# Last mixer: silu from a sigmoid and a multiply, and the gate's wide product in a later stage

**Profiler page.** The page is one execution under the profiler, slowest core; times in us unless marked ns, Lnnn a source line. Parts: engine busy times, 40 slices in busy tenths (PEclk is TensorE's granted clock), DMA queues, the critical chain, the costliest instruction groups (busy, mean ns, idle before and its releaser), DMA issues.

```text
span 365.3 us, 7859 instructions; the slowest of 8 cores (346.2 to 365.3 us)
## 1 busy us (share of the span) xinstructions
PE 327.6 (90%) x3212; PEld 220.5 (60%) x3228; DVE 196.4 (54%) x598; ACT 151.5 (41%) x262; POOL 15.4 (4%) x34
## 2 busy tenths in 40 slices
PE   7789989999989998999899878999899789997983
PEld 4577854645636555899665546455435677684462
DVE  4567886245165545111355463754585595874533
ACT  4453432543622353544424545315226575331432
POOL 3001100000000003000000000000002100010100
PEclk9998888888888888888899999999999899999998
DMA  7999997000000000000000000000000000000000
GB/s 176 305 333 327 308 344 234 2 2 0 2 0 3 2 2 0 0 3 0 0 2 2 2 1 0 2 2 2 0 2 2 4 2 2 2 4 2 2 0 14
DMA packets 2307, 19.07 MB, mean 52 GB/s; under 512 B 224, under 2 KB 992, under 8 KB 1376
## 3 DMA queue, kind: packets, MB, share of 16 engines
q1 hardware_dynamic: 2272, 18.58, 16.3%
HBM read 18.45 MB, written 0.13 MB: 51 GB/s over the span
## 4 chain that ended last, share of the span: by engine, by line
PE 73%; DVE 18%; issue 3%; ACT 3%; DMA 1%; DVEq 0%; ACTq 0%; SPq 0%
PE PS L309 10%; PE PS L1367 6%; PE PS L1346 6%; PE PS L1127 5%; PE PS L1093 4%; PE PS L1137 3%; PE PS L1017 2%; PE PS L782 2%; PE PS L783 2%; PE PS L1105 2%; PE PS L1725 2%; DVE turned L1237 2%; PE PS L1154 2%; PE PS L768 2%; DVE stats L411 2%
## 5 line engine op out<-in xcount | busy, mean ns | idle before, releaser
L309 PE MATMUL PS<-masks 128*128 128x512 bf16 x230 | 62.8, 401 | 6.3 <-DVE mv L414 1.6
L309 PEld LDWEIGHTS PS<-masks 128*128 128x128 bf16 x245 | 22.6, 103 | 35.7 <-issue 9.9
L1223 ACT ACTIVATE big<-PS 128x1536 f32<-128x1536 f32 (+4 forms) x25 | 26.8, 1091 | 36.3 <-PE PS L1127 36.3
L159 ACT ACT_TABLE_LOAD x32 | 41.1, 1283 | 1.3 <-PEq L2440 0.7
L1093 PE MATMUL PS<-masks 128*128 128x256 bf16 (+1 forms) x128 | 25.9, 301 | 2.5 <-DVE qk L1241 0.8
L1237 DVE TENSOR_REDUCE turned<-PS 128x4 f32<-128x512 f32 (+2 forms) x24 | 20.3, 887 | 10.7 <-PE PS L1105 10.7
L1401 ACT ACTIVATE big<-PS,w_l_attend 128x256 f32<-128x256 f32 x32 | 14.4, 477 | 14.5 <-PE PS L1367 13.5
L1093 PEld LDWEIGHTS PS<-masks 128*128 128x128 bf16 x128 | 11.7, 100 | 14.1 <-issue 5.5
L489 ACT ACTIVATE sd<-mv 128x2 f32<-128x2 f32 x18 | 3.7, 204 | 38.2 <-DVE mv L414 31.8
L1127 PE MATMUL PS<-qk 32*128 32x128 f32 (+2 forms) x320 | 19.2, 358 | 0.0
L1346 PEld LDWEIGHTS PS<-w_l_down,big 128*128 128x128 f32 x128 | 18.3, 223 | 0.5
(11 more groups left out here) (352 smaller groups left out, 578.1 us busy)
## 6 DMA issues: line engine op xcount, KB each, us to landing
w_l_up<-in_l_up SPq DMA_DIRECT2D x2, 2048.0 KB, 33.0
w_l_down<-in_l_down SPq DMA_DIRECT2D x2, 2048.0 KB, 38.9
w_l_experts<-in_l_experts SPq DMA_DIRECT2D x1, 3038.0 KB, 14.4
w_l<-in_l SPq DMA_DIRECT2D x1, 2993.5 KB, 55.7
w_l_attend<-in_l_attend SPq DMA_DIRECT2D x1, 1724.0 KB, 22.0
w_l_mixer<-in_l_mixer SPq DMA_DIRECT2D x1, 912.0 KB, 47.2
w_l_mixer<-in_l_mixer SPq DMA_DIRECT2D x1, 529.0 KB, 15.7
w_l_mixer<-in_l_mixer SPq DMA_DIRECT2D x1, 256.0 KB, 5.1
```

Source lines behind the costliest of these rows:

```text
L159: act.preload_act_table(func)
L309: pe.matmul(self.PS[:, bank, :], self.ident_bf[:], self.masks[:, 0:512].bitcast(BF16), start=True, stop=True)
L1223: act.activation(ex[g % 2][:, :, c0:c1], PS[:, base:base + 4, c0:c1], ACT.Exp, scale=scale).then_inc(exp_ready, 1)
```

**Timings so far.**

| | us |
|---|---|
| median of 3 runs | 366.29 (365.71 to 366.33) |
| the profiled execution: its time | 367.08 |
| its span on the slowest core (core 0) | 365.3 |
| TensorE matmul busy | 327.6 (90%) |
| VectorE busy | 196.4 (54%) |
| ScalarE busy | 151.5 (41%) |
| GpSimd busy | 15.4 (4%) |
| span and mean granted TensorE clock, cores 0 to 3 (median) | 364.4, clock 0.911 |
| span and mean granted TensorE clock, cores 4 to 7 (median) | 347.0, clock 0.993 |

**Reference program.**

```python
q = silu(x @ Wq).reshape(b, n, H, DK)          # H = 8 heads, DK = 16
k = silu(x @ Wk).reshape(b, n, H, DK)
v = (x @ Wv).reshape(b, n, H, DK)
f = x @ Wf1 @ Wf2                              # through 16 columns to H * M, M = 64
log_f = log_sigmoid(f).reshape(b, n, H, M)
s = 1.0 - exp(log_f)
ov = _gsa(q, k, v, s, log_f)                   # a scan, a softmax over the M slots, a scan back
gate = x @ Wg1 @ Wg2                           # through 16 columns to 128
out = ov * sigmoid(gate)
og = out per head * rsqrt(mean(out ** 2) + EPS)
return og * norm_w @ Wo
```

**Modification.** The two silu activations of ScalarE become sigmoid activations that write the same tiles, and VectorE multiplies each by the linear values, still in PSUM. The narrow product of the decay is issued ahead of k and q. The keep-warm matmuls of the opening are gone. The gate's narrow product stays there; its wide product moves to `l3soft`, behind the values' products, into a free half of a bank, with a plain copy to `U` on ScalarE; its sigmoid runs in place at the start of ScalarE's part of `l3back`, behind a load of the sigmoid table. The norm ahead loads the sigmoid table in place of silu's, so the second load in the opening is gone. The higher pair products no longer wait for the gate.

```diff
--- before.py
+++ after.py
@@ -1601,41 +1601,33 @@
     def of_tile(ap, t):
         return ap.rearrange("p (s c) -> p s c", s=HP)[:, :, t * P:(t + 1) * P]
 
-    norm(net, net.X, "ln", T=net.UT, before=before, table=ACT.Silu)
-    with net.stage("l3proj", "projected taken narrow copied wide decay_ready s_ready suffixed u_copied k_copied gate_lin gate_ready multiplied cleared") as (
-            block, projected, taken, narrow, copied, wide, decay_ready, s_ready, suffixed, u_copied, k_copied, gate_lin, gate_ready, multiplied, cleared):
+    norm(net, net.X, "ln", T=net.UT, before=before, table=ACT.Sigmoid)
+    with net.stage("l3proj", "projected gated taken narrow copied wide decay_ready s_ready suffixed u_copied k_copied multiplied cleared") as (
+            block, projected, gated, taken, narrow, copied, wide, decay_ready, s_ready, suffixed, u_copied, k_copied, multiplied, cleared):
         @block.tensor
         def _(pe):
             net.after(pe, "pe")
+            pe.matmul(PS[0:16, 6, 0:TOK], w["L3a_wf1"][:], net.UT[:], start=True, stop=True).then_inc(narrow, 1)
             for n, (name, g) in enumerate((("L3a_wk", 0), ("L3a_wk", 1), ("L3a_wq", 0), ("L3a_wq", 1))):
                 pe.matmul(PS[:, n, 0:TOK], w[name][:, g, :], net.UT[:], start=True, stop=True).then_inc(projected, 1)
-            pe.matmul(PS[0:16, 6, 0:TOK], w["L3a_wf1"][:], net.UT[:], start=True, stop=True).then_inc(narrow, 1)
             pe.matmul(PS[0:16, 7, 0:TOK], w["L3a_wg1"][:], net.UT[:], start=True, stop=True).then_inc(narrow, 1)
-            net.keep_warm(pe, WARM_WIDE, bank=5)
             pe.wait_ge(copied, 1)
             for i in range(2):
                 for s in (2 * i, 2 * i + 1):
                     ins = pe.matmul(PS[:, 4 + i, s % 2 * TOK:(s % 2 + 1) * TOK], net.padded("l3", "L3a_wf2")[:, s * P:(s + 1) * P], net.narrow[:, 0, :],
                                     start=True, stop=True)
                 ins.then_inc(wide, 1)
-            pe.wait_ge(copied, 2)
-            for t in range(NT):
-                ins = pe.matmul(PS[:, 6, t * P:(t + 1) * P], net.narrow[:, 1, t * P:(t + 1) * P], net.padded("l3", "L3a_wg2"), start=True, stop=True)
-            ins.then_inc(gate_lin, 1)
 
         @block.scalar
         def _(act):
             net.after(act, "act")
             for i, dst in enumerate((k_rows, q_rows)):
                 act.wait_ge(projected, 2 * (i + 1))
-                act.activation(dst, PS[:, 2 * i:2 * i + 2, 0:TOK], ACT.Silu).then_inc(taken, 1)
-            load_table(net, act, ACT.Sigmoid)
+                act.activation(dst, PS[:, 2 * i:2 * i + 2, 0:TOK], ACT.Sigmoid).then_inc(gated, 1)
             for i in range(2):
                 act.wait_ge(wide, i + 1)
                 act.activation(prefix[:, tile(i)], PS[:, 4 + i, :], ACT.Sigmoid).then_inc(decay_ready, 1)
             act.activation(source_all, flat(PS[:, 4:6, :]), ACT.Sigmoid, scale=-1.0).then_inc(s_ready, 1)
-            act.wait_ge(gate_lin, 1)
-            act.activation(net.U[:], PS[:, 6, 0:TOK].rearrange("p (t d) -> p t d", t=NT), ACT.Sigmoid).then_inc(gate_ready, 1)
 
         @block.gpsimd
         def _(pool):
@@ -1651,11 +1643,15 @@
             net.after(dve, "dve")
             dve.wait_ge(narrow, 1)
             dve.tensor_copy(net.narrow[0:16, 0, :], PS[0:16, 6, 0:TOK]).then_inc(copied, 1)
+            dve.wait_ge(gated, 1)
+            dve.tensor_tensor(k_rows, k_rows, PS[:, 0:2, 0:TOK], ALU.mult).then_inc(taken, 1)
+            dve.wait_ge(narrow, 2)
+            dve.tensor_copy(net.narrow[0:16, 1, :], PS[0:16, 7, 0:TOK]).then_inc(copied, 1)
             dve.wait_ge(taken, 1)
             for l in range(4):
                 dve.tensor_copy(packed(k_even[:, l * TOK:(l + 1) * TOK], l), even(k_flat, l)).then_inc(k_copied, 1)
-            dve.wait_ge(narrow, 2)
-            dve.tensor_copy(net.narrow[0:16, 1, :], PS[0:16, 7, 0:TOK]).then_inc(copied, 1)
+            dve.wait_ge(gated, 2)
+            dve.tensor_tensor(q_rows, q_rows, PS[:, 2:4, 0:TOK], ALU.mult).then_inc(taken, 1)
             for l in range(4, LAST):
                 dve.tensor_copy(packed(k_even[:, l * TOK:(l + 1) * TOK], l), even(k_flat, l)).then_inc(k_copied, 1)
             dve.wait_ge(taken, 2)
@@ -1730,7 +1726,6 @@
             pairs(range(4), 0).then_inc(low_ready, 1)
             pe.wait_ge(k_copied, LAST)
             pe.wait_ge(s_ready, 1)
-            pe.wait_ge(gate_ready, 1)
             pairs(range(4, LAST), 4).then_inc(high_ready, 1)
             pe.wait_ge(low_masked, 1)
             for g in range(2):
@@ -1865,6 +1860,8 @@
                     ins.then_inc(v_ready, 1)
             for t in range(NT):
                 ins = pe.matmul(PS[:, 6, t * P:(t + 1) * P], net.UT[:, t * P:(t + 1) * P], w["L3a_wv"][:], start=True, stop=True)
+            for t in range(NT):
+                ins = pe.matmul(PS[:, 6, TOK + t * P:TOK + (t + 1) * P], net.narrow[:, 1, t * P:(t + 1) * P], net.padded("l3", "L3a_wg2"), start=True, stop=True)
             ins.then_inc(rest_lin, 1)
             for t in range(NT):
                 pe.wait_ge(exp_ready, t + 1)
@@ -1881,7 +1878,8 @@
                 act.wait_ge(v_ready, t + 1)
                 act.activation(v_flat[:, tile(t)], PS[:, 2 + t, :], ACT.Identity).then_inc(v_taken, 1)
             act.wait_ge(rest_lin, 1)
-            act.activation(net.R[:], PS[:, 6, 0:TOK].rearrange("p (t d) -> p t d", t=NT), ACT.Identity).then_inc(rest_taken, 1)
+            act.activation(net.R[:], PS[:, 6, 0:TOK].rearrange("p (t d) -> p t d", t=NT), ACT.Identity)
+            act.activation(net.U[:], PS[:, 6, TOK:2 * TOK].rearrange("p (t d) -> p t d", t=NT), ACT.Identity).then_inc(rest_taken, 1)
             for t in range(NT):
                 act.wait_ge(scaled, 2 * (t + 1))
                 act.activation(of_tile(soft_slots, t), PS[:, 4 + t, :].rearrange("p (s c) -> p s c", s=HP), ACT.Identity).then_inc(slots_ready, 1)
@@ -1902,8 +1900,8 @@
 
     order = (0, 1, 6, 2, 7, 3, 4, 5)
     acts = [l >= MASKED_LEVELS for l in order]
-    with net.stage("l3back", "summed rec_ready returned kept_dve kept_act out_ready diag_mul diag_ready gate_scaled v_scaled") as (
-            block, summed, rec_ready, returned, kept_dve, kept_act, out_ready, diag_mul, diag_ready, gate_scaled, v_scaled):
+    with net.stage("l3back", "gate_ready summed rec_ready returned kept_dve kept_act out_ready diag_mul diag_ready gate_scaled v_scaled") as (
+            block, gate_ready, summed, rec_ready, returned, kept_dve, kept_act, out_ready, diag_mul, diag_ready, gate_scaled, v_scaled):
         @block.tensor
         def _(pe):
             pe.wait_ge(rest_taken, 1)
@@ -1972,6 +1970,9 @@
 
         @block.scalar
         def _(act):
+            load_table(net, act, ACT.Sigmoid)
+            act.wait_ge(rest_taken, 1)
+            act.activation(net.U[:], net.U[:], ACT.Sigmoid).then_inc(gate_ready, 1)
             for n, l in enumerate(order):
                 if acts[n]:
                     act.wait_ge(returned, n + 1)
```

**After the run.** New time over old: 1.0062, so slower.

The changed kernel takes 368.86 us (median of 12 runs) against 366.60 for the one before (12 runs): ratio 1.0062, 95% interval 1.0040 to 1.0084. It is slower, by about 2.3 us. Runs of one kernel come out at two levels some 16 us apart (near 366 and near 350 us for the kernel before), which differ in what lies ahead of the last mixer, so a run is compared only with runs before of the same level.

A forecast was written before the change was run, and what follows sets the result against it. The prediction took TensorE's order of work to set the end of both changed stretches: pairs 0.7 us earlier, 0.4 us given back in the softmax stage, so -0.3 us and 366.0 us, with a range of 364.9 to 367.1.

The forecast's parts named there:

- The pairs start 0.7 us earlier: Opening of the last mixer: without warm matmuls and gate product, the pair products start 0.7 us earlier, not 1.2.
- VectorE's chain of narrow copy, k copies and multiply: Opening: from about 279.7, narrow copy 0.41, k copies 0.88, multiply 0.70 us; with semaphores q is finished near 281.8.
- 0.4 us is given back: Softmax stage: the gate product, 0.44 us of TensorE without slack, starts the first scaling about 0.4 us later.
- The table load and the gate's sigmoid on the way back off the path: Way back: ScalarE's new load and sigmoid end near 319.7, ahead of its next work there, so they cost nothing.
- The sum, -0.7 + 0.4: Whole kernel: earlier pairs and later first scaling add to -0.3 us, giving 366.0 us, little more than the runs' spread.
- The clock: Behind the pairs: mean clock 0.65 for 4.9 us could swamp the sum; moving that stretch away could gain 1.5 us.
- its way to a slower kernel: Low clock comes earlier, over decay and pair products (3.6 us at full clock), adding 1.2 us net, for 367.5 us.
- The chance of 0.19 for slower: Whole kernel: chance 0.19 of slower by over 0.2%, against 0.53 for within 0.2% and 0.28 for faster.

**Why the prediction was wrong.**

The main cause of the slowdown: q, now finished by VectorE's multiply, is ready only when the pair products are due. TensorE reads its program in blocks of 256 instructions, which come as packets of 16.4 KB on a queue that the profile calls "instruction". The sequencer, which reads the program ahead of the engine, gets past its wait for q 5.01 us behind the moment when the transposed input is complete, instead of 4.33, and the next packet comes 0.66 us later. The pairs run out of instructions before that block is there: TensorE stands inside them (the "break") for 1.20 to 1.88 us instead of 0 to 0.74, and in the profiled executions its granted clock falls to half behind that in all eight cores instead of one.

Four runs bear on this. One such wait added to the kernel before, which delays no instruction by itself, made it slower by 0.89% (0.58 to 1.20) and its breaks 0.98 to 1.65 us long. With silu alone put back in the changed kernel, so that q is early again and TensorE's program stays as it is, it took 366.14 to 367.51 us, as the kernel before. With the warm matmuls alone taken out of the kernel before no difference could be told. With q as late as in the changed kernel but 48 instructions more ahead of the mixer, so that a block ends elsewhere and the needed packet comes ahead of the wait, the break was gone in all eight cores, and the kernel took 366.9 us, 2.0 less than the changed one, although those instructions cost 1.2 us elsewhere.

Point by point:

- "The pairs start 0.7 us earlier": 0.75 earlier (5.11 us behind the transposed input instead of 5.86). Right, and VectorE's chain of narrow copy, k copies and multiply came out as summed. There was some luck in it: VectorE's other multiply, of k, ahead of that chain, stood in no sum (0.69 us), and it ended at 280.60 on core 3, as the second narrow product did.
- "0.4 us is given back" in the softmax stage, by TensorE's product for the gate in a place without slack: at the first scaling it was 0.44 (5.15 us instead of 4.71 from the start of the stage), and with the gate alone put back into the opening it was 4.71 again. That much is right. But half of it comes back at once: the second half of the turning back had 0.22 us of slack, as it waited for the second exponential, and the four scalings take 1.42 us instead of 1.64. To the end of the kernel the move costs 0.24 us.
- The table load and the gate's sigmoid on the way back off the path: from the first scaling to the end the median core takes 49.56 us against 49.78, and ScalarE is done 1.13 us before its next work there (core 3). Right.
- The sum, -0.7 + 0.4, which took the earlier start of the pairs as a gain that lasts to the first transpose behind them (the first turning): this step failed. From the start of the pairs to the first turning the changed kernel takes 7.2 us where the one before took 5.6. The trace of before had shown the pairs broken for 0.74 us, put down to "issue", with no semaphore; the forecast did not speak of it and so carried it over as a constant. But the end of the break is set by the packet: in both kernels TensorE goes on 2.2 to 2.8 us after it comes. An earlier start of the pairs only makes the break longer (0.7 of the 1.3 us by which it grew), and the late wait for q, which moved the packet from 5.5 to 6.2 us behind the transposed input, made the rest.
- The clock: the forecast named a low clock as what could swamp the sum, for better or worse, and its way to a slower kernel had it fall over the decay and pair products without saying what would set it off. It fell at the end of the break or behind it, from about 9 to 16 us behind the transposed input in six cores. With the wait added to the kernel before, two cores had equal breaks of 1.38 us and only one of them a low clock: it made 1.9 us of difference up to the softmax stage. The chance of 0.19 for slower was too low for a term that was known to be larger than the sum.

Where the gain went: 0.75 won at the start, 1.6 lost from the pairs to the first turning (1.3 of it the longer break), 1.6 from there to the softmax stage under the low clock, and 0.2 by the gate's move. That makes 2.7; the ends of the median cores differ by 2.8, as differences of medians do not add up exactly. The times of the kernels, which go by the slowest core, differ by 2.3; in the kernel before the slowest core is one with a low clock too.

Open: how far the break brings on the low clock. With the wait added to the kernel before three cores with breaks of 1.24 to 1.38 us kept the full clock, and with the 48 instructions added to the changed kernel four of eight cores had a low one without any break. Why it lasts 3.4 us in some cores and 6.8 in others is open too. That the request goes out exactly where the block before ends was not isolated; the break's places (records 130, 133, 137, 202, and none where 113 was due) fit blocks of 256 instructions, and in the two kernels, with the wait added, with the gate put back and with the warm matmuls taken out the packet came 0.9 to 1.8 us after the sequencer's wait for q. With silu alone put back it came 2.1 to 2.3 us after it, so there something else held the request, which no run shows.

**What to carry to other kernels.**

An idle time that the profile puts down to "issue" inside a long run of small matmuls is not a constant: look whether its place is a fixed count in the engine's program and whether a packet of 16 KB of the instruction queue comes 2 to 3 us ahead of its end. If it does, starting the run earlier gains little by itself. Before such a run, results that its first wait needs should be ready well ahead, not just in time: a wait that ends together with the work ahead of it looks free and can cost a microsecond. If that can't be had, count the instructions, so that no block ends within the run, or its request falls ahead of the wait.

**What the runs showed of the hardware.**

- TensorE's program arrives in blocks of 256 instructions with fixed ends: 14 fewer instructions ahead moved the break from record 130 to 137, 6 fewer to 133, and 126 more to 202.
- The packet comes 5.3 to 6.1 us behind the transposed input in the kernel before (6.1 in the core with the longest break) and 6.0 to 6.8 in the changed kernel, and TensorE goes on 2.2 to 2.8 us after it. Windows of 0.1 us, the kernel before on core 0, which goes on at 285.08:

```profile
282.60:282.70 0.10, 0.10 (x29) 0.10 (x28) 0.00 (x0) 0.10 (x2) 0.00 (x0) 1.00 0.57 164
```

- With 33 matmuls of 32x64, in three groups of 11, in place of three of 128x512 in the expert layer ahead, the clock fell to half in six of eight cores (0.50), on core 0 at 255.5 us, where the first group ran from 254.3, although TensorE shows as busy for 2.00 of 2.00 us in most of the windows there. With all warm matmuls kept and 12 small ones added, in three groups of 4, the clock stayed full there.
- The sequencer asks for blocks while the engine still waits: with 12 small matmuls added the packet came 0.4 to 0.8 us ahead of the complete transposed input in all eight cores, and TensorE's first product of the opening starts 0.05 us behind it.
